# Weight quantisation of the scan loop moved from VectorE to GpSimd, and the front, the loads and the late stages put in another order

## Chip, cores and metric

The kernel runs on one core of a Trainium2 chip. The metric is the device time of one execution in microseconds; the median of three runs of the kernel before is 413.77 us.

## What is computed

Two layers, each a mixer and a mixture of experts, over x of shape (4, 256, 256), 1024 tokens of 256. In the code of the reference, cut:

```python
# layer 0: attention matrix from ctx, applied to normed x; then top-1 experts with capacity
energy = einsum('bnd,bmd->bnm', ctx @ Wq.T + bq, ctx @ Wk.T + bk)
x = x + einsum('bln,bmn->blm', layernorm(x), softmax(energy))
x = x + top1_experts(layernorm(x), gate, wi, wo)        # 8 experts, 160 slots, gelu, f32
# layer 1: state-space mixer with 16 states, a scan over 256 positions
for t: state = state * exp(d_t * A) + (d_t * u_t) * B_t;  y_t = sum(state * C_t)
x = x + (y + D * u) * silu(layernorm(x))
# then top-2 experts with rows and weights quantised in blocks of 32 (mxfp8), and a shared expert
q = clip(xb / scale, -448, 448).astype(float8_e4m3fn) * scale
```

The second layer's mixer takes its input from ctx, so its loop runs beside the first layer's experts. The expert weights `w13` and `w2` are quantised in the kernel too. For them `scale` is a power of two from the block's largest value, and the rounding to the fp8 grid is done by adding and subtracting a number that depends on the value's exponent.

## The kernel before

Five engines run five hand-written programs (`@block.tensor`, `scalar`, `vector`, `gpsimd`, `sync`), which meet only at semaphores; each engine does its program in order. There is no planner at run time; the order of each queue is what the source says.

**Front** (0 to 85 us): loads; queries, keys, energies and softmax; normalisation of x (`moments`, `normed`); the mixed rows added to x; second normalisation; TensorE's transposed token rows (`gate_rows`) and the gate products (line 612), which VectorE turns into slot numbers; GpSimd scatters the rows to `dispatched` by eight indirect DMAs (line 1684). For the mixer, `projection`, `last_tap` and `other_taps` make u, `input_states(h)` makes B and C for half h of the batch (`split_input_states` splits them in three bf16 parts), and `step_sizes(h)` with `take_step_sizes(h)`, an exponential, an addition of 1 (line 1363) and a logarithm make `delta`. ScalarE's copy `sel` (line 882) makes the selector by which TensorE spreads B and C.

**Loop** (85 to 262 us): 32 steps, two halves of 16 states. In a step s VectorE does `read(s-1)` and `drive(s+1)`, each with one operand in PSUM, and `scan(s)`, whose two operands are in SBUF. ScalarE makes the decays (line 921), TensorE spreads B and C (line 572), sums the products (line 581) and does the first layer's experts in between (lines 668 and 681).

**Weight pairs**: twelve pieces of the second layer's weights, 128 x 1024, of which 0 to 2 are quantised in the front, 3 to 9 in the loop, one every four steps from step 2 on, and 10 and 11 after it. Pair j passes: largest value and scales (`weight_scales`, VectorE), scaling (`weight_scaled`, GpSimd, line 1650), exponent mask and grid (`weight_grids`, VectorE, lines 1247 and 1249), addition of the grid (`weight_on_grid`, GpSimd, line 1655), subtraction (`weight_off_grid`, GpSimd, line 1661), clip (`weight_clip`, VectorE, line 1255), scaling back (`weight_restored`, GpSimd, line 1667), transposes (TensorE, line 509) and a copy (ScalarE, line 937). In the loop GpSimd waits for the scan of step `begun(j) + 2` ahead of the subtraction, and VectorE clips after the scan of step `begun(j) + 3`.

**After the loop**: gate, third normalisation, routing to 40 units of 64 rows, quantising of the chosen rows in chunks (`XCHUNKS`), scattered by GpSimd (line 1719, 16 indirect DMAs), loaded by SP, six units of expert work, scattered back (line 1741), loaded again and added. TensorE's `unused_products` (line 607) fill its time ahead of the first transposes.

Of the kernel before, what the change touches and what calls it, by code (L numbers as in the profile page):

```python
# [10 lines left out]
ALU = mybir.AluOpType  # L11
# [3 lines left out]
P = 128  # L15
# [4 lines left out]
QMAX = 448.0  # L20
# [29 lines left out]
def xattn_moe_ssm_moe(nc, a, out):  # L50
# [35 lines left out]
    with ExitStack() as ctx:  # L86
# [172 lines left out]
        XCHUNKS = [1] + [2] * ((TT - 2) // 2) + [1]  # L259
# [33 lines left out]
        def values(i):  # L293
# [22 lines left out]
            "ctx", "x", "wqk", "bqk", "ipw", "cw", "cb", "xpw", "dtw", "dtb", "alog", "dcol", "gw", "ebias", "sw")}  # L316
# [57 lines left out]
        LOOP_LAST = PAIRS_W - WLATE - 1  # L374
        SLOTS_PE = (E0 + 1) * IC
# [34 lines left out]
        def _(pe):  # L410
# [108 lines left out]

            pe.wait_ge(ld["xpw"], 16)  # L520
# [11 lines left out]
            projection(0, 0)  # L532
            projection(1, 0)
# [29 lines left out]
            input_states(0)  # L563
            step_sizes(0)
            for b in range(B):
                gate_rows(b)
# [67 lines left out]
            step_sizes(1)  # L634
            pe.wait_ge(hot_ready, 1)
            ranks(early_v.take(pe, "rank0"), hotb, False).then_inc(early_v.filled, 1)
            input_states(1)
# [212 lines left out]
            for k in range(NU + 2):  # L850
# [7 lines left out]
                if k >= NU:  # L858
                    pe.wait_ge(up_v.emptied, NU - 1)
                    pe.wait_ge(up_g.emptied, len(up_g.turn) - 1)  # L860
                    shared(k - NU)
# [5 lines left out]
            shared(2)  # L867
            shared(3)
# [3 lines left out]
        def _(act):  # L872
# [8 lines left out]
            act.wait_ge(fold_ready, 1)  # L881
            nc.scalar.copy(sel[:], fold[:].unsqueeze(2).to_broadcast([96, 32, P])).then_inc(sel_ready, 1)
# [57 lines left out]
            soft(0)  # L940
            soft(1)
            K40 = DR + 2 * NS
# [7 lines left out]
            act.wait_ge(ld["cb"], 16)  # L950
            act.wait_ge(ld["cw"], 16)
            last_tap(0, 0)
            last_tap(1, 0)
# [9 lines left out]
            take_lnxT(3)  # L963
            take_attT(2)
# [17 lines left out]
            take_step_sizes(0)  # L982
            for b in range(B):
                nc.scalar.copy(tokT[:, :, b * S:(b + 1) * S], four(empty(early_a, f"tokT{b}"))).then_inc(early_a.emptied, 1)
            take_w(1, early_a)
            take_step_sizes(1)
# [142 lines left out]
        def _(dve):  # L1129
# [110 lines left out]
            def weight_grids(j):  # L1240
# [6 lines left out]
                v.tensor_scalar(m.bitcast(U16), high, EXP_MASK_HIGH, None, ALU.bitwise_and).then_inc(wgrid_step, 1)  # L1247
                dve.wait_ge(wgrid_step, j + 1)
# [36 lines left out]
            dve.wait_ge(ld["x"], 16)  # L1285
# [6 lines left out]
            normed()  # L1292
            normalize(0)
            normalize(1)
# [584 lines left out]
```

## Time and profile before

| | us |
|---|---|
| median of 3 runs (lowest, highest) | 413.77 (412.15, 415.24) |
| the profiled execution | 414.24 |
| its span | 412.1 |
| VectorE busy in the span | 352.0 (85%) |
| TensorE busy in the span | 286.1 (69%) |
| GpSimd busy in the span | 177.8 (43%) |
| ScalarE busy in the span | 176.1 (43%) |
| mean granted clock of TensorE | 0.825 of 2.4 GHz |

The span is the time between the first and the last instruction of the profiled execution; the 2.1 us to its own time lie around it. The shares are means over stages with different limits, so the stages have to be looked at one by one.

### The profile page before, as it was taken

Reading aid. Unit: us, or ns where it says so; the run is one execution under the profiler, and the core shown is the slowest. Engines: PE = TensorE matmul, PEld = TensorE weight load, DVE = VectorE, ACT = ScalarE, POOL = GpSimd, SP = SyncE. Lnnn points to the kernel's source line nnn. Section 1 sums busy time; section 2 is a strip of 40 time slices with the busy share of each in tenths; the row PEclk is TensorE's granted clock in tenths of the full one; section 3 lists DMA queues with packets and bytes.
Section 4 is the critical chain, followed back from the end, with each engine's and each line's share of the span. In section 5 each row is a group of like instructions: output and inputs, shape, how many; then the busy total and the mean of one; then the engine's idle time right before and its main releaser. Section 6 shows DMA issues by size and latency. Waiting matters only on the chain. (4 is left out here: it accounts for less than half of the span.)

```text
span 412.1 us, 5270 instructions
## 1 busy us (share of the span) xinstructions
PE 286.1 (69%) x1750; PEld 219.5 (53%) x1750; DVE 352.0 (85%) x543; ACT 176.1 (43%) x280; POOL 177.8 (43%) x125
## 2 busy tenths in 40 slices
PE   4966989125979979979898743566690077785850
PEld 3545484003769978979898622535340035563640
DVE  0999944999999997999899999998899947989725
ACT  5665237470863572784386610215014015433310
POOL 3352652831434342332334481335027781357750
PEclk9996955555699998999999965598596569999895
DMA  7998000142104661754431040020001131001218
GB/s 187 349 346 174 1 0 2 64 132 84 54 0 153 205 225 56 256 204 132 177 113 63 31 127 26 1 78 0 2 13 39 39 104 38 2 21 62 90 52 289
DMA packets 36203, 41.09 MB, mean 100 GB/s; under 512 B 4120, under 2 KB 31825, under 8 KB 36178
## 3 DMA queue, kind: packets, MB, share of 16 engines
q1 hardware_dynamic: 33938, 35.51, 27.5%
q0 software_dynamic: 2240, 5.26, 3.8%
q8 instruction: 15, 0.25, 0.2%
q14 instruction: 10, 0.08, 0.1%
HBM read 31.56 MB, written 9.72 MB: 100 GB/s over the span
## 5 line engine op out<-in xcount | busy, mean ns | idle before, releaser
L1271 DVE TENSOR_TENSOR_SCAN early<-early 128x1024 f32<-128x1024 f32 x27 | 61.7, 2283 | 0.0
L572 PE MATMUL psum<-bc,sel 96*128 96x512 bf16 x64 | 27.6, 441 | 36.7 <-DVE early L1278 20.2
L668 PE MATMUL psum<-xdT,ring 128*128 128x160 f32 x256 | 46.3, 308 | 4.5 <-ACT hT L1004 4.4
L681 PE MATMUL psum<-hT,ring 128*128 128x160 f32 x256 | 45.8, 304 | 2.6 <-ACT xdT L1008 2.4
L581 PE MATMUL psum<-identf,early 128*128 128x128 f32 x256 | 39.8, 307 | 5.9 <-DVE early L1278 5.9
L668 PEld LDWEIGHTS psum<-xdT,ring 128*128 128x128 f32 x256 | 40.5, 197 | 6.1 <-ACT hT L1004 4.8
L1278 DVE TENSOR_TENSOR early<-psum,early 128x1024 f32<-128x1024 f32 x32 | 38.7, 1210 | 5.8 <-PE psum L581 5.0
L581 PEld LDWEIGHTS psum<-identf,early 128*128 128x128 f32 x256 | 35.8, 161 | 10.3 <-DVE early L1278 6.3
L681 PEld LDWEIGHTS psum<-hT,ring 128*128 128x128 f32 x256 | 38.8, 193 | 3.9 <-ACT w13T L937 2.8
L1263 DVE TENSOR_TENSOR early<-psum,du 128x1024 f32<-128x1024 f32 x32 | 38.8, 1214 | 0.0
L1655 POOL TENSOR_TENSOR wv<-wv,wm 128x1024 f32<-128x1024 f32 x10 | 21.3, 2134 | 40.1 <-DVE wm L1249 35.9
L921 ACT ACTIVATE early<-delta,aneg 128x510 f32<-128x510 f32 x54 | 34.4, 708 | 3.8 <-DVE spare L1376 3.7
L1667 POOL TENSOR_TENSOR wqb<-wm,wsc 128x1024 bf16<-128x1024 bf16 x10 | 19.1, 1912 | 29.5 <-DVE wm L1255 29.5
L1004 ACT ACTIVATE hT<-psum 128x480 f32<-128x480 f32 (+1 forms) x24 | 12.6, 527 | 41.5 <-PE psum L668 41.4
L1719 POOL DMA_INDIRECT routed<-early,dest_u x16 | 19.8, 1237 | 24.3 <-DVE early L1535 20.6
L572 PEld LDWEIGHTS psum<-bc,sel 96*128 96x128 bf16 x64 | 6.4, 101 | 44.1 <-DVE early L1278 23.2
L1661 POOL TENSOR_TENSOR wm<-wv,wm 128x1024 bf16<-128x1024 f32 x10 | 21.3, 2134 | 15.1 <-issue 7.6
L1741 POOL DMA_INDIRECT chosen_out<-delta,out_row x20 | 23.0, 1150 | 7.7 <-issue 5.7
L802 PE MATMUL psum<-w13T,xdT 128*128 x160 | 23.0, 291 | 3.5 <-ACT xdT L1100 2.0
L1650 POOL TENSOR_TENSOR wv<-wraw,wsc 128x1024 f32<-128x1024 f32 x6 | 11.5, 1913 | 28.9 <-DVE wsc L1232 28.9
L607 PE MATMUL psum<-sel,onesb 96*128 96x512 bf16 x38 | 10.8, 445 | 18.6 <-DVE ring L1541 18.6
L802 PEld LDWEIGHTS psum<-w13T,xdT 128*128 128x128 bf16 x160 | 15.9, 100 | 9.8 <-issue 4.2
(272 smaller groups left out, 656.0 us busy)
## 6 DMA issues: line engine op xcount, KB each, us to landing
ring<-in_L_ffn_wi_dram SPq DMA_DIRECT2D x8, 1024.0 KB, 8.2
ring<-in_L_ffn_wo_dram SPq DMA_DIRECT2D x8, 1024.0 KB, 6.7
wraw<-in_L_ffn_w_dram SPq DMA_DIRECT2D x7, 512.0 KB, 3.7
early<-in_L_ffn_w_dram SPq DMA_DIRECT2D x5, 512.0 KB, 4.4
ring<-chosen_out SPq DMA_DIRECT2D x8, 256.0 KB, 4.5
routed<-zeros SPq DMA_DIRECT2D x1, 1290.0 KB, 15.5
dispatched<-zeros SPq DMA_DIRECT2D x1, 1280.0 KB, 14.3
expert_rows<-erow SPq DMA_DIRECT2D x5, 256.0 KB, 2.3
```

Of the source, the lines that this page charges most:

```text
L572: nc.tensor.matmul(bank, sel[:, n if which == "B" else NS + n, :], bc3[:, h * HALF:(h + 1) * HALF], start=True, stop=True).then_inc(bc_v.f ...
L581: mm = nc.tensor.matmul(ssm_yT[:, b, o:o + P], rows_c[:, c, b * L + lt * P:b * L + (lt + 1) * P], identf[:], start=first and lt == 0 and c ...
L668: mm = nc.tensor.matmul(hidden.bank[:, j * CAP:(j + 1) * CAP], ring_wi[e % 2][:, c, i * P:(i + 1) * P], xdT[:, c, e * CAP:(e + 1) * CAP], ...
L681: mm = nc.tensor.matmul(outputs.bank[:, c * CAP:(c + 1) * CAP], ring_wo[e % 2][:, k, c * P:(c + 1) * P], hT[:, e % 2, k, :], start=(k == 0 ...
L802: mm = nc.tensor.matmul(out_[:, t * HID:(t + 1) * HID], xrT[i % 2][:, 2 * p + t, c, q, :], w13T[:, bass.ds(e, 1), c, cols], start=(q == 0 ...
L921: nc.scalar.activation(dst[:, :, 1:L], src[:, :, 1:L], ACT.Exp, scale=aneg[:, c, n:n + 1]).then_inc(dA_ready, 1)
L1263: v.tensor_tensor(dbu[s % 2], b_spread, half(du, h), ALU.mult).then_inc(bc_v.emptied, 1)
L1271: v.tensor_tensor_scan(flat(hst[s % 2]), flat(dA[s % NDA]), flat(dbu[s % 2]), 0.0, ALU.mult, ALU.add).then_inc(scan_done, 1)
L1278: v.tensor_tensor(prod[s % 2], c_spread, hst[s % 2], ALU.mult).then_inc(bc_v.emptied, 1)
L1655: link(g.tensor_tensor(val, val, m, ALU.add))
L1661: g.tensor_tensor(w_low[own(j)], val, m, ALU.subtract).then_inc(wr_ready, 1)
L1741: g.indirect_dma_start(out=rout, out_offset=bass.IndirectOffsetOnAxis(ap=out_row[:, tile:tile + 1], axis=0), in_=ro[(i - 1) % 2][:, t * H: ...
```

## The change

For the pairs 3 to 9 (`LOOP_PAIRS`) the grid (maximum and product) and the clip (minimum and maximum) are instructions of GpSimd, the mask stays on VectorE; GpSimd's wait for the scan ahead of the subtraction is gone, so that mask, grid, addition, subtraction, clip and scaling back follow each other. Pair 9 is scaled back right behind its subtraction. Around this, several orders differ: the loads of x (four in place of one, further ahead) and of weights; ScalarE's `sel` copy and `last_tap`; VectorE's scales, grids and softmax scalings in the front; `projection`, `input_states(1)`, `step_sizes` and `gate_rows` on TensorE, with what belongs to them on ScalarE and VectorE; pair 11's scales; the chunks (2,2,2,1,1 in place of 1,2,2,2,1); the shared expert's last products.

```diff
-        XCHUNKS = [1] + [2] * ((TT - 2) // 2) + [1]
+        XCHUNKS = [2] * ((TT - 2) // 2) + [1, 1]
+        LOOP_PAIRS = range(WEARLY, LOOP_LAST + 1)
 # TensorE
+            projection(0, 0)
+            projection(1, 0)
             pe.wait_ge(ld["xpw"], 16)
...
-            projection(0, 0)
-            projection(1, 0)
             input_states(0)
+            input_states(1)
+            gate_rows(0)
+            gate_rows(1)
             step_sizes(0)
-            for b in range(B):
-                gate_rows(b)
+            gate_rows(2)
+            gate_rows(3)
+            step_sizes(1)
...
             weights_transposed(1, early_a)
-            step_sizes(1)
             pe.wait_ge(hot_ready, 1)
             ranks(early_v.take(pe, "rank0"), hotb, False).then_inc(early_v.filled, 1)
-            input_states(1)
...
-                    shared(k - NU)
+                    if k == NU:
+                        shared(0)
...
-            shared(2)
-            shared(3)
+            for b in range(1, B):
+                shared(b)
 # ScalarE
-            act.wait_ge(fold_ready, 1)
-            nc.scalar.copy(sel[:], ...).then_inc(sel_ready, 1)
...
             soft(0)
+            act.wait_ge(ld["cb"], 16)
+            act.wait_ge(ld["cw"], 16)
+            last_tap(0, 0)
             soft(1)
+            last_tap(1, 0)
...
             take_lnxT(3)
+            act.wait_ge(fold_ready, 1)
+            nc.scalar.copy(sel[:], ...).then_inc(sel_ready, 1)
             take_attT(2)
...
-            take_step_sizes(0)
             for b in range(B):
+                if b == 2:
+                    take_step_sizes(0)
                 nc.scalar.copy(tokT[...], four(empty(early_a, f"tokT{b}"))).then_inc(early_a.emptied, 1)
+            take_step_sizes(1)
             take_w(1, early_a)
-            take_step_sizes(1)
 # VectorE: the front is now
+            for t in range(TT):
+                if t % 2 == 0:
+                    dve.wait_ge(ld_x[t // 2], 16)
                 ins = statistics(t)
             moments(ins)
             weight_scales(0)
+            normed()
             row_max(0)
             row_max(1)
+            weight_grids(0)
             normalize(0)
             dve.wait_ge(ld["cw"], 16)
             other_taps(0, 0, 1)
+            normalize(1)
             row_max(2)
             row_max(3)
+            weight_clip(0)
             other_taps(1, 0, 2)
             normalize(2)
             normalize(3)
+            weight_scales(1)
             other_taps(0, 1, 3)
             other_taps(1, 1, 4)
             weight_grids(1)
...
             weight_grids(2)
+            split_input_states(1).then_inc(bc_ready, 1)
...
             v.tensor_tensor(sh, lg, wide(top), ALU.subtract).then_inc(shift_ready, 1)
+            dve.wait_ge(w_ready, 1)
+            dve.wait_ge(first_a.emptied, first_a.count("dt11"))
+            v.tensor_scalar(delta[:], pw[:], 1.0, None, ALU.add).then_inc(w1_ready, 1)
...
             weight_clip(2)
-            split_input_states(1).then_inc(bc_ready, 1)
-            dve.wait_ge(w_ready, 1)
-            dve.wait_ge(first_a.emptied, first_a.count("dt11"))
-            v.tensor_scalar(delta[:], pw[:], 1.0, None, ALU.add).then_inc(w1_ready, 1)
 # VectorE: weight_grids, the loop, behind it
+                if j in LOOP_PAIRS:
+                    return
                 dve.wait_ge(wgrid_step, j + 1)
                 v.tensor_scalar(m, m, QSUB, QGRID, ALU.max, ALU.mult).then_inc(wm_ready, 1)
...
-                if rounded is not None:
-                    weight_clip(rounded)
...
-            weight_clip(LOOP_LAST)
             normed()
+            weight_scales(PAIRS_W - 1)
...
-            weight_scales(PAIRS_W - 1)
 # GpSimd
             def weight_on_grid(j):
+                if j in LOOP_PAIRS:
+                    pool.wait_ge(wgrid_step, j + 1)
+                    g.tensor_scalar(m, m, QSUB, QGRID, ALU.max, ALU.mult).then_inc(wm_ready, 1)
                 pool.wait_ge(wm_ready, j + 1)
                 link(g.tensor_tensor(val, val, m, ALU.add))
...
                 g.tensor_tensor(w_low[own(j)], val, m, ALU.subtract).then_inc(wr_ready, 1)
+                if j in LOOP_PAIRS:
+                    pool.wait_ge(wr_ready, j + 1)
+                    g.tensor_scalar(w_low[own(j)], w_low[own(j)], QMAX, -QMAX, ALU.min, ALU.max).then_inc(wclip_ready, 1)
...
                 weight_on_grid(j)
-                pool.wait_ge(scan_done, begun(j) + 3)
                 weight_off_grid(j)
...
             weight_off_grid(LOOP_LAST)
+            weight_restored(LOOP_LAST)
             inverse_root(3)
...
-            weight_restored(LOOP_LAST)
 # SP
+            for b in range(B):
+                sp.dma_start(x[:, 2 * b:2 * b + 2, :], x_rows[:, 2 * b:2 * b + 2, :]).then_inc(ld_x[b], 16)
             (the two bqk loads)
+            sp.dma_start(wraws[0]..., w13_rows[0]).then_inc(ld_w[0], 16)
             (ipw, cw)
-            sp.dma_start(x[:], rows(a["x"])).then_inc(ld["x"], 16)
...
-            weight_pair(0)
-            for e in range(2):
-                first_weights(e)
-                second_weights(e)
             (zeros to dispatched)
             weight_pair(1)
+            first_weights(0)
+            second_weights(0)
+            weight_pair(2)
+            weight_pair(3)
+            first_weights(1)
+            second_weights(1)
             (zeros to routed)
-            weight_pair(2)
-            weight_pair(3)
```

## Rows read from the trace of the kernel before

**Rows 1.** Busy time by stretch: length, each engine's busy us, clock, DMA share, GB/s.

```profile
core 0: us, PE busy (x) PEld busy (x) DVE busy (x) ACT busy (x) POOL busy (x), PEclk, DMA share, GB/s
56.00:58.00 2.00, 2.00 (x11) 2.00 (x11) 0.52 (x2) 0.00 (x0) 1.49 (x1) 0.50 0.00 0
...
123.00:222.00 99.00, 90.57 (x670) 85.92 (x671) 93.52 (x85) 58.29 (x83) 35.55 (x18) 0.98 0.48 163
222.00:262.00 40.00, 21.66 (x133) 17.46 (x132) 39.43 (x53) 11.21 (x17) 18.74 (x12) 0.74 0.17 53
```

**Rows 2.** VectorE's line of time, front: start us, us, instruction, [idle before].

```profile
10.40 2.71 DVE L1152 BATCH_NORM_STATS2 st<-x_rows 128x6 f32<-128x256 f32 x8 [10.40 <-DMA x_rows<-in_x_dram]
...
31.61 2.34 DVE L1197 TENSOR_SCALAR early<-early,rsum 128x256 f32<-128x256 f32 x2
...
73.63 1.21 DVE L1363 TENSOR_SCALAR delta<-hT 128x2048 f32<-128x2048 f32 x1
...
84.93 2.36 DVE L1263 TENSOR_TENSOR early<-psum,du 128x1024 f32<-128x1024 f32 x2
```

**Rows 3.** GpSimd's line of time, front, same columns.

```profile
2.07 0.30 POOL L1625 MEMSET zeros<- 128x256 f32 x1
...
31.63 1.91 POOL L1650 TENSOR_TENSOR wv<-wraw,wsc 128x1024 f32<-128x1024 f32 x1 [0.83 <-DVE wsc L1232]
```

**Rows 4.** TensorE's line of time, front, and the second gate.

```profile
47.10 1.96 PE L480 MATMUL psum<-u,xpT 128*96 128x512 f32 x4
...
53.25 1.94 PE L560 MATMUL psum<-identf,tok 128*128 128x128 f32 x8 [1.25 <-ACT early L984]
54.98 6.84 PE L612 MATMUL psum<-gwT,early 128*128 128x8 f32 x32
...
280.75 3.64 PE L612 MATMUL psum<-gwT,early 128*128 128x8 f32 x32
```

**Rows 5.** ScalarE's line of time, front.

```profile
3.24 3.60 ACT L882 COPY sel<-fold 96x4096 bf16<-96x4096 bf16 x1 [1.18 <-POOL fold L1629]
...
35.16 0.59 ACT L906 COPY early<-psum 128x512 f32<-128x512 f32 x1 [5.18 <-PE psum L462]
...
69.01 1.91 ACT L988 ACTIVATE hT<-hT 128x2048 f32<-128x2048 f32 x1
```

**Rows 6.** VectorE's line of time, loop, weight pair 3.

```profile
105.62 0.43 DVE L1249 TENSOR_SCALAR wm<-wm 128x1024 bf16<-128x1024 bf16 x1
106.09 1.23 DVE L1278 TENSOR_TENSOR early<-psum,early 128x1024 f32<-128x1024 f32 x1
...
108.36 2.28 DVE L1271 TENSOR_TENSOR_SCAN early<-early 128x1024 f32<-128x1024 f32 x1
...
113.01 2.43 DVE L1271 TENSOR_TENSOR_SCAN early<-spare,early 128x1024 f32<-128x1024 f32 x1
115.36 0.39 DVE L1255 TENSOR_SCALAR wm<-wm 128x1024 bf16<-128x1024 bf16 x1
```

**Rows 7.** VectorE's waits over the span: total us, times, longest.

```profile
DVE early L1278 <- PE psum L581: 5.0, 3, 2.6
```

**Rows 8.** GpSimd's line of time, loop, weight pair 3.

```profile
106.13 2.14 POOL L1655 TENSOR_TENSOR wv<-wv,wm 128x1024 f32<-128x1024 f32 x1 [3.53 <-DVE wm L1249]
111.14 2.15 POOL L1661 TENSOR_TENSOR wm<-wv,wm 128x1024 bf16<-128x1024 f32 x1 [2.88 <-issue]
```

**Rows 9.** VectorE's line of time behind the loop.

```profile
284.11 1.22 DVE L1216 TENSOR_REDUCE wsc<-wraw 128x32 f32<-128x1024 f32 x1 [1.46 <-POOL wqb L1667]
...
286.55 1.64 DVE L1453 TENSOR_SCALAR r<-r 128x64 f32<-128x64 f32 x1 [0.32 <-ACT r L1069]
```

**Rows 10.** GpSimd's line of time, same stretch.

```profile
286.23 1.91 POOL L1650 TENSOR_TENSOR ring<-wraw,wsc 128x1024 f32<-128x1024 f32 x1 [2.22 <-DVE wsc L1232]
```

**Rows 11.** TensorE and GpSimd ahead of the routed units.

```profile
328.70 5.71 PE L607 MATMUL psum<-sel,onesb 96*128 96x512 bf16 x16 [18.64 <-DVE ring L1541]
335.82 0.40 PE L794 MATMUL psum<-identb,u 128*128 128x128 bf16 x4 [1.40 <-DMA u<-routed]
...
330.23 2.00 POOL L1719 DMA_INDIRECT routed<-early,dest_u  x1 [0.30 <-issue]
```

More of the change, by code:

```diff
@@ L315, in xattn_moe_ssm_moe @@
         ld = {n: sem("ld_" + n) for n in (
-            "ctx", "x", "wqk", "bqk", "ipw", "cw", "cb", "xpw", "dtw", "dtb", "alog", "dcol", "gw", "ebias", "sw")}
+            "ctx", "wqk", "bqk", "ipw", "cw", "cb", "xpw", "dtw", "dtb", "alog", "dcol", "gw", "ebias", "sw")}
+        ld_x = [sem(f"ld_x{b}") for b in range(B)]
         ld_wi, ld_wo = [sem(f"ld_wi{i}") for i in range(2)], [sem(f"ld_wo{i}") for i in range(2)]
@@ L878, in four @@
                 return bank.rearrange("p (c t) -> p c t", c=HC)
-            act.wait_ge(fold_ready, 1)
-            nc.scalar.copy(sel[:], fold[:].unsqueeze(2).to_broadcast([96, 32, P])).then_inc(sel_ready, 1)
             for g in range(2):
@@ L949, in _ @@
             nc.scalar.copy(dtwT, src[0:DR, 112:112 + DI]).then_inc(first_a.emptied, 1)
[L950 to L953, printed above, removed]
             take_lnxT(0)
@@ L963, in _ @@
             take_lnxT(3)
+            act.wait_ge(fold_ready, 1)
+            nc.scalar.copy(sel[:], fold[:].unsqueeze(2).to_broadcast([96, 32, P])).then_inc(sel_ready, 1)
             take_attT(2)
@@ L1283, in take_first_sums @@
                 v.tensor_copy(half(u, 0), ssm_yT).then_inc(y_ready, 1)
-            dve.wait_ge(ld["x"], 16)
             for t in range(TT):
+                if t % 2 == 0:
+                    dve.wait_ge(ld_x[t // 2], 16)
                 ins = statistics(t)
@@ L1289, in _ @@
             weight_scales(0)
+            normed()
             row_max(0)
             row_max(1)
-            normed()
+            weight_grids(0)
             normalize(0)
-            normalize(1)
-            weight_grids(0)
             dve.wait_ge(ld["cw"], 16)
             other_taps(0, 0, 1)
+            normalize(1)
             row_max(2)
             row_max(3)
+            weight_clip(0)
             other_taps(1, 0, 2)
-            weight_clip(0)
-            weight_scales(1)
             normalize(2)
             normalize(3)
+            weight_scales(1)
             other_taps(0, 1, 3)
@@ L1394, in _ @@
             for s in range(STEPS + 1):
-                new, scaled, rounded = begins_at(s), begins_at(s - 1), begins_at(s - 3)
-                if rounded == LOOP_LAST:
-                    rounded = None
+                new, scaled = begins_at(s), begins_at(s - 1)
                 if s >= 1:
@@ L1750, in _ @@
                 sp.dma_start(wqk[:, j, :], a[f"L0_xattn_W{n}"]).then_inc(ld["wqk"], 16)
+            x_rows = rows(a["x"])
+            for b in range(B):
+                sp.dma_start(x[:, 2 * b:2 * b + 2, :], x_rows[:, 2 * b:2 * b + 2, :]).then_inc(ld_x[b], 16)
             for j, n in enumerate(("q", "k")):
                 sp.dma_start(bqk[:, j:j + 1], a[f"L0_xattn_b{n}"].rearrange("(p o) -> p o", o=1)).then_inc(ld["bqk"], 16)
+            sp.dma_start(wraws[0].rearrange("p (q d) -> p q d", q=4), w13_rows[0]).then_inc(ld_w[0], 16)
             sp.dma_start(ipw, a["L1_xattn_in_proj_w"].rearrange("(c p) d -> p c d", p=P)).then_inc(ld["ipw"], 16)
             sp.dma_start(cw[:], a["L1_xattn_conv_w"].rearrange("(c p) k -> p c k", p=P)).then_inc(ld["cw"], 16)
-            sp.dma_start(x[:], rows(a["x"])).then_inc(ld["x"], 16)
             sp.dma_start(cb[:], col(a["L1_xattn_conv_b"])).then_inc(ld["cb"], 16)
```

## The prediction

> **What bounds the kernel now.** I read the stage table first, then VectorE's own line of time through front, loop and end, then the other engines beside the places where VectorE stands still, then the list of waits. In the stage table [rows 1] look at two things. From 123 to 222 TensorE and VectorE are both nearly full (90.6 and 93.5 of 99 us), and the waits list says which one leads: VectorE waits 5.0 us for TensorE's sums of states, in three places [rows 7], so TensorE sets that stretch. From 222 to 262 VectorE is busy 39.4 of 40 and TensorE half: there every VectorE instruction is path. The loop before 123 is the same. In the front the granted clock is the third thing: 0.50, the 1.2 GHz level, at 56 to 58 [rows 1], under the gate products.
>
> Before the loop one chain counts: attention, second normalisation, TensorE's gate products (54.98 to 61.82) [rows 4], VectorE's routing, the step sizes, and the first scan's input at 84.93 [rows 2]. I call 61.82 G. GpSimd's big elementwise operations (2.1 us) hold VectorE up where they meet the wrong instruction. VectorE's two normalising instructions at 31.61 take until 33.95, since GpSimd multiplies from 31.63 to 33.54 [rows 2, 3]; a small one at 286.55 ends at 288.19, GpSimd's multiply beside it at 288.14 [rows 9, 10]. A scan is touched in one place only: 2.43 us at 113.01 against 2.28 at 108.36, where GpSimd's subtraction runs from 111.14 to 113.29 [rows 6, 8]. Elsewhere GpSimd's loop work stands between scans, beside read and drive, which take one operand from PSUM.
>
> **The change part by part.**
>
> *Loads.* The rows of x come in four loads and four places earlier in SP's queue; VectorE now waits 10.40 us for them [rows 2]. Six of its eight statistics no longer follow the whole load (three quarters of 2.71, 2.0 us); the earlier place I put at 0.7, between 0 and 1.9. What is late next is the attention energy, which comes from ctx and doesn't move, so most of the 2.7 is slack for what is put ahead of it. Weight pair 0 lands earlier, expert 1's weights later, behind pairs 2 and 3; the first are wanted only in the loop, and I count nothing.
>
> *Front order.* The first softmax scaling now stands right behind pair 0's grid, which starts GpSimd's addition (2.1 us), so it will be blocked as at 31.61; the block there (1.9) goes, as pair 1's scales come later. These cancel. ScalarE's copy of the selector (3.60) moves from the start, where nothing was due, into its hole of 5.18 us ahead of the third attention transpose [rows 5]. It fits only if that transpose comes no more than 5.18 - 3.60 = 1.6 us earlier. So the attention moves by -1.6 and no more; bounds 0 and -3.
>
> *TensorE ahead of the gate.* The second half's input states and step sizes go ahead of the gate products. Each is four products of 512 columns; the input states of the first half took 1.96 at full clock [rows 4], so +3.9. TensorE's idle 1.25 at 53.25 [rows 4] is filled: -1.25. The gate products start at 54.98 - 1.6 + 3.9 - 1.25 = 56.0. They took 6.84 at the lower level and the same 32 took 3.64 at 280.75 [rows 4]. The level fell around that idle; with it filled I take the higher, so G becomes 59.7, or 62.9 at the lower.
>
> *Gate to loop.* Today 84.93 - 61.82 = 23.1. VectorE's 1 + exp(-|.|) stands at G + 11.8 (73.63) [rows 2], behind step sizes, input states and their splitting. In the changed order the exponential follows only pair 1's transposes and copy. ScalarE's exponential itself is 1.91 [rows 5]; with transposes, copy and table load I put its end at G + 5.0, estimated, 4 to 7. Then 1.2 for the addition, 1.8 for rank sums and clip 2 that now stand behind it, and the 10.1 that today lies between the addition's end and 84.93: 18.1. The loop starts at 59.7 + 18.1 = 77.8, **-7.1**. The cover is the dispatch: slot numbers come about when they did, and the rows read back must be there after the first four steps. I take that as held; if it is gone, the loop's gain is given back there, at worst all 7.1.
>
> *Loop.* Each of pairs 3 to 8 takes 0.43 (grid) and 0.39 (clip) from VectorE [rows 6]: -0.82. GpSimd gets both, and its wait for the scan goes. Their price on GpSimd no row shows. GpSimd's memset of 256 columns took 0.30 [rows 3], so 1024 columns at four times that 1.2, with the fixed part counted four times; the two-input operation, 2.14 [rows 8], is the upper end and VectorE's own 0.43 the lower. I take 1.2: like the memset it has fewer than two streams to read. GpSimd then runs grid and addition from the mask's release: 0.08 + 1.2 + 0.08 + 2.14 = 3.5 us, where read and drive between two scans leave 2.27 (106.09 to 108.36). The next scan is held for 1.23. The subtraction waits in turn for that scan and then fits. The clip follows just as the next scan is due; whichever starts first: 1.2 or 0, I take 0.6. In sum 1.83 - 0.82 = +1.0 a pair. Queued behind the held scan on VectorE are read, drive and all later steps; TensorE waits for its sums. Pairs 3 and 8 lie where VectorE leads: +2.0. Pairs 4 to 7 cost 4.0, under the 5.0 of waiting [rows 7]: nothing; without that cover 4.0. Pair 9 loses its grid only: -0.4. **Sum +1.6**, bounds -2.1 (no holding) and +15.6 (below).
>
> The Trainium skill, SBUF — State Buffer, section Who interferes with whom, has GpSimd and a VectorE instruction with two SBUF inputs block one another for a whole instruction; a scan is one, and the 0.15 us above is all that this trace shows of it. By that rule the holds are as counted; without it the second rival is the case. The GPSIMD Engine Reference, section 3.1, gives 1.03 cycles an element for short one-input bodies, an estimate of 0.88 us here, and with it the sum would be 404.1; no run here shows it.
>
> *End of the loop to the routing.* Pair 9's restoring and pair 11's scales go ahead of the row maxima. The 1.46 wait at 284.11 goes [rows 9]. The new scales' small instructions meet GpSimd's 1.91 multiply after their 1.2 reduction: +0.7. The multiply of pair 11 no longer meets the one at 286.55, which lost 1.4 [rows 9, 10]; the clip ahead of the normalisation goes, 0.3. **-2.4**, bounds -1 and -3.
>
> *Chunks 2,2,2,1,1.* VectorE's work is the same. GpSimd's scatters end the stage: six of them now follow the fourth chunk, in future four follow the third and four more after, so the last ends some 1.4 before 332.23 (330.23 + 2.00) [rows 11]. The next limit is TensorE's filler, which ends at 334.41 (328.70 + 5.71) while the rows start it at 335.82: **-1.3**, bounds 0 and -1.4. The later shared products leave GpSimd's last scatters where they are: 0, bounds -0.5 and 0.5.
>
> The profiled execution took 414.24, 412.1 span and 2.1 around it, 0.1% above the median 413.77. Sum: -7.1 + 1.6 - 2.4 - 1.3 = -9.2, so **405.0 us**.
>
> **The rivals.**
>
> *TensorE stays at the lower level* (1.2 GHz) through the moved products: for it speaks that the level was low from 54 to 70 with TensorE busy; against, that the idle ahead is filled. The gate alone costs 3.2, with the two moved sets 3.9 more, so 408.2 to 412.1, centre 410. A lost dispatch cover ends in the same band.
>
> *Scans are not held*, since almost no row shows it: the loop is -2.1 instead of +1.6, so 401.3.
>
> *GpSimd's new instructions are as slow as its two-input ones* and the scans lose each race. Then addition and clip each hold a scan for 2.1: 4.3 - 0.8 = 3.5 a pair, +7.0 for pairs 3 and 8, 14.0 - 5.0 for pairs 4 to 7, -0.4, so +15.6 in the loop and **419.0**, slower than before. It decides from a hold of 3.5 a pair: 6 x 2.7 - 5.4 is the 10.8 gained elsewhere. For it: GpSimd is everywhere slower than VectorE on like work. Against: one input, two bytes an element.
>
> *The change doesn't do what it says* isn't a case: the instructions move by their queues.
>
> **How the numbers follow.** Forecast 0.44 (402.5 to 409), lower level 0.24, no holding 0.14, slow GpSimd 0.18 (413 to 420). The range 400.5 to 416 leaves out the far half of the last and little below. A change of under 1%, 4.1 us, can hardly be told from none here; below 409.6 lie the forecast but for 0.02, the second rival and a tenth of the first: faster 0.58, same 0.26, slower 0.16.
>
> **What would show it.** The first scan's input near 77.8; 32 gate products in 3.6 or 6.8 us; GpSimd's grid and clip rows near 1.2 us; in the loop scans of 3 to 4 us in place of 2.28 where an addition runs, twice a pair at most; VectorE's waits for TensorE in the loop shrinking from 5.0; no 1.46 gap before the routing; the filler running up to the first transposes. It is wrong if scans lose more than 3.5 a pair, if TensorE is the loop's bound up to its end, or if the second normalisation is not earlier at all.

## The result, and the profile after

| | before | after |
|---|---|---|
| median, us | 413.99 (4 runs, 412.15 to 415.24) | 408.66 (4 runs, 408.12 to 409.57) |
| the profiled execution; its span | 414.24; 412.1 | 409.57; 407.8 |
| ratio of after to before | | 0.9877 (95%: 0.9835 to 0.9919) |

The change makes the kernel 1.2% faster, 5.3 us, where 405.0 was forecast. Ratios here and below leave disturbed runs out, medians of the experiments don't. The span is 4.3 us shorter in the two profiles. It divides so, in us (the marks are VectorE's first scan input, the normalisation ahead of the mixer's gate, the first chunk of routed rows, TensorE's first transposes of those rows, and the end):

| stretch | before | after | difference | forecast |
|---|---|---|---|---|
| start to first scan's input | 84.9 | 82.7 | -2.2 | -7.1 |
| loop, to the normalisation ahead of the mixer's gate | 178.0 | 179.5 | +1.4 | +1.6 |
| to the first chunk of routed rows | 36.9 | 35.6 | -1.2 | -2.4 |
| to the first transposes | 36.0 | 34.8 | -1.3 | -1.3 |
| to the end | 76.3 | 75.3 | -1.0 | 0 |

**The front.** VectorE's line of time in the kernel after (start us, us, instruction, in brackets the idle time before it and what ended it) answers to [rows 2]:

```profile
6.49 0.75 DVE L1158 BATCH_NORM_STATS2 st<-x_rows 128x6 f32<-128x256 f32 x2 [6.49 <-DMA x_rows<-in_x_dram]
...
19.31 4.45 DVE L1203 TENSOR_SCALAR early<-early,rsum 128x256 f32<-128x256 f32 x2
...
50.30 2.59 DVE L1171 TENSOR_SCALAR tok<-x_rows,mv,rstd 128x256 f32<-128x256 f32 x8
...
68.37 1.23 DVE L1360 TENSOR_SCALAR delta<-hT 128x2048 f32<-128x2048 f32 x1 [3.19 <-ACT hT L994]
...
71.68 1.61 DVE L1377 TENSOR_TENSOR w<-r,r 128x8 f32<-128x8 f32 x1
...
82.70 2.36 DVE L1271 TENSOR_TENSOR early<-psum,du 128x1024 f32<-128x1024 f32 x2
```

x arrives 3.9 us earlier, and by 50.30 this is gone. The largest single loss is the softmax scaling at 19.31: two small instructions, which take 0.6 together elsewhere, end at 23.76. GpSimd's line of time says why: pair 0's addition and subtraction lie beside all of it, and pair 2's scaling back lies beside the instruction at 71.68, whose like takes 0.17 elsewhere.

```profile
19.28 2.12 POOL L1662 TENSOR_TENSOR wv<-wv,wm 128x1024 f32<-128x1024 f32 x1 [4.43 <-DVE wm L1257]
21.48 2.13 POOL L1668 TENSOR_TENSOR wm<-wv,wm 128x1024 bf16<-128x1024 f32 x1
...
71.36 1.91 POOL L1677 TENSOR_TENSOR wqb<-wm,wsc 128x1024 bf16<-128x1024 bf16 x1 [9.38 <-DVE wm L1263]
```

**TensorE's gate products** (its line of time, and the stage table with busy us of each engine, granted clock, DMA share and GB/s) answer to [rows 1, 4]:

```profile
57.50 5.71 PE L618 MATMUL psum<-gwT,early 128*128 128x8 f32 x32
```

```profile
54.00:56.00 2.00, 2.00 (x11) 1.15 (x10) 1.90 (x4) 2.00 (x4) 0.88 (x1) 1.00 0.00 0
56.00:58.00 2.00, 2.00 (x9) 0.88 (x7) 1.93 (x4) 2.00 (x5) 0.41 (x1) 1.00 0.00 0
58.00:60.00 2.00, 2.00 (x15) 2.00 (x15) 1.93 (x3) 1.52 (x3) 1.92 (x2) 0.73 0.00 0
60.00:62.00 2.00, 2.00 (x12) 2.00 (x11) 1.97 (x1) 0.00 (x0) 1.98 (x1) 0.50 0.00 0
```

The idle time ahead of the gate is filled, TensorE is busy all 2.00 us of every row, and its granted clock falls from 1.00 (2.4 GHz) to 0.50 (1.2 GHz) all the same.

**The loop, pair 3**, on VectorE and on GpSimd (beside [rows 6, 8]):

```profile
102.71 0.67 DVE L1253 TENSOR_SCALAR wm<-wv 128x1024 uint16<-128x1024 uint16 x1
...
105.56 2.28 DVE L1279 TENSOR_TENSOR_SCAN early<-early 128x1024 f32<-128x1024 f32 x1
...
110.21 3.93 DVE L1279 TENSOR_TENSOR_SCAN early<-spare,early 128x1024 f32<-128x1024 f32 x1
```

```profile
103.47 3.66 POOL L1660 TENSOR_SCALAR wm<-wm 128x1024 bf16<-128x1024 bf16 x1 [3.08 <-DVE wm L1253]
107.22 2.57 POOL L1662 TENSOR_TENSOR wv<-wv,wm 128x1024 f32<-128x1024 f32 x1
109.86 2.14 POOL L1668 TENSOR_TENSOR wm<-wv,wm 128x1024 bf16<-128x1024 f32 x1
112.08 2.89 POOL L1671 TENSOR_SCALAR wm<-wm 128x1024 bf16<-128x1024 bf16 x1
115.06 1.91 POOL L1677 TENSOR_TENSOR wqb<-wm,wsc 128x1024 bf16<-128x1024 bf16 x1
```

The grid takes 3.66 and ends beside the scan at 105.56, which stays at 2.28. The addition starts beside the end of that scan and takes 0.45 longer than its 2.12. The subtraction starts 0.35 ahead of the next scan and holds it: 3.93. The clip, which takes 1.04 when nothing hinders it, waits for that scan. Of the 32 scans four take 3.9 like this one and one, at pair 8, 3.18. VectorE's waits for TensorE's sums shrink from 5.0 [rows 7] to

```profile
DVE early L1286 <- PE psum L587: 3.6, 3, 1.7
```

**Behind the loop**, GpSimd and VectorE (beside [rows 9]): pair 9's grid alone is 3.64, so its scaling back meets the variance instruction, which takes 1.82 (0.17 without a neighbour), and the reciprocal root for the normalisation behind the mixer's gate waits for that.

```profile
264.91 3.64 POOL L1660 TENSOR_SCALAR wm<-wm 128x1024 bf16<-128x1024 bf16 x1 [4.26 <-DVE tok L1171]
...
273.06 1.04 POOL L1671 TENSOR_SCALAR wm<-wm 128x1024 bf16<-128x1024 bf16 x1
274.18 1.91 POOL L1677 TENSOR_TENSOR wqb<-wm,wsc 128x1024 bf16<-128x1024 bf16 x1
```

```profile
274.30 1.82 DVE L1165 TENSOR_SCALAR vare<-mv 128x8 f32<-128x8 f32 x1
...
297.78 1.28 DVE L1528 TENSOR_TENSOR wraw<-tok,du 128x512 f32<-128x512 f32 x2
```

The last scatter and TensorE's filler, beside [rows 11]: the scatters now end at 328.07, and the filler runs up to the first transposes.

```profile
326.70 1.37 POOL L1728 DMA_INDIRECT routed<-early,dest_u  x1 [0.30 <-issue]
```

```profile
326.25 6.44 PE L613 MATMUL psum<-sel,onesb 96*128 96x512 bf16 x16 [19.38 <-DVE ring L1545]
332.53 0.39 PE L798 MATMUL psum<-identb,u 128*128 128x128 bf16 x4
```

### The profile page after: what moved, and what is told of

It is laid out like the page before. It is cut to its first block and busy times, and to the rows that moved or that the text cites. A ratio compares the mean times of both kernels' runs of the same rounds, so it can differ in the third digit from the quotient of the medians.

```text
span 407.8 us, 5273 instructions
## 1 busy us (share of the span) xinstructions
PE 280.3 (69%) x1750; PEld 215.9 (53%) x1750; DVE 362.4 (89%) x529; ACT 175.8 (43%) x280; POOL 224.9 (55%) x139
## 5 line engine op out<-in xcount | busy, mean ns | idle before, releaser
L1279 DVE TENSOR_TENSOR_SCAN early<-early 128x1024 f32<-128x1024 f32 x27 | 65.9, 2441 | 0.0
L1660 POOL TENSOR_SCALAR wm<-wm 128x1024 bf16<-128x1024 bf16 x7 | 25.4, 3633 | 22.8 <-DVE wm L1253 18.5
L1728 POOL DMA_INDIRECT routed<-early,dest_u x16 | 18.4, 1148 | 24.5 <-DVE early L1539 20.2
L1662 POOL TENSOR_TENSOR wv<-wv,wm 128x1024 f32<-128x1024 f32 x10 | 24.0, 2403 | 11.2 <-DVE wm L1257 10.6
L806 PE MATMUL psum<-w13T,xdT 128*128 x160 | 21.8, 280 | 3.5 <-ACT xdT L1106 2.0
```

The costliest lines, as they stand in the source:

```text
L806: mm = nc.tensor.matmul(out_[:, t * HID:(t + 1) * HID], xrT[i % 2][:, 2 * p + t, c, q, :], w13T[:, bass.ds(e, 1), c, cols], start=(q == 0 ...
L1279: v.tensor_tensor_scan(flat(hst[s % 2]), flat(dA[s % NDA]), flat(dbu[s % 2]), 0.0, ALU.mult, ALU.add).then_inc(scan_done, 1)
L1660: g.tensor_scalar(m, m, QSUB, QGRID, ALU.max, ALU.mult).then_inc(wm_ready, 1)
L1662: link(g.tensor_tensor(val, val, m, ALU.add))
```

## The experiments

Each ratio is to the kernel before, measured beside the experiment on the same chip. The experiments 1 to 4, 5 to 8, 9 to 11 and 12 ran on four different chips, so a difference of medians across these groups says less than one within a group.

**The three parts, each alone.** The loop's move in the kernel before; the change without the loop's move; and the late part in the kernel before.

```diff
 # e1_loop_alone, in the kernel before; e2_rest_alone takes the same lines out of the kernel after,
 # and there pair 9 is scaled back behind the last reciprocal root, not ahead of it
+                if j in LOOP_PAIRS:
+                    pool.wait_ge(wgrid_step, j + 1)
+                    g.tensor_scalar(m, m, QSUB, QGRID, ALU.max, ALU.mult).then_inc(wm_ready, 1)
...
+                    g.tensor_scalar(w_low[own(j)], w_low[own(j)], QMAX, -QMAX, ALU.min, ALU.max).then_inc(wclip_ready, 1)
...
-                pool.wait_ge(scan_done, begun(j) + 3)
```

```diff
 # e3_late_alone
-        XCHUNKS = [1] + [2] * ((TT - 2) // 2) + [1]
+        XCHUNKS = [2] * ((TT - 2) // 2) + [1, 1]
 (pair 11's scales behind normed(), weight_restored(LOOP_LAST) ahead of weight_scaled(late[0]), shared(1) to shared(3) last)
```

> The kernel before with the loop's part of the change alone: pairs 3 to 9 get grid and clip on GpSimd, the subtraction follows the addition with no wait for the scan; front, loads and late stages stay as they were. Theory A (the move itself costs: in the changed kernel the loop from the first scan's input to the third normalisation was 1.4 us longer, and one scan a pair was held 1.65 us by the subtraction): slower by 1.4 to 3, 415.4 to 417, with scans of 3.9 us once a pair. Theory B (the move pays, since VectorE loses 0.8 us of work a pair, and the 1.4 came from the loop starting earlier against the same experts): 411 to 413.5.

Measured: 413.25 against 413.97 for the kernel before, ratio 0.9979 (0.9942 to 1.0016): no difference that shows. Theory A's +1.4 to +3 is refuted, though its held scans are there (3.92 to 3.93 four times, 3.17 once).

> The changed kernel with the loop as before: grid and clip on VectorE, the subtraction behind the scan of step begun + 2; front, loads, gate order and late stages as changed (pair 9 scaled back behind the third reciprocal root, ahead of pair 10's scaling). Theory A: the loop's 1.4 comes back, and pair 9's 3.64 us grid leaves the end of the loop: 406 to 407.5. Theory B (the loop's move brings a part of the gain): 409.5 to 412.

Measured: 410.77, ratio 0.9922 (0.9889 to 0.9955). Theory A's 406 to 407.5 is missed, the time lies in theory B's range. The trace gives the loop 179.7 us (82.50 to 262.20) with the old order too, against 178.0 in the profile of before: the +1.4 of the two first profiles is no more than one execution differs from another.

> The kernel before with the late part alone: chunks 2,2,2,1,1, pair 11's scales behind the third normalisation, pair 9 scaled back ahead of pair 10's scaling, the shared expert's later products at the end. Theory A (most of the gain is made behind the loop: 1.2 up to the first chunk, 1.3 in the scatters, 1.0 behind them): faster by 3 to 4, 410 to 411. Theory B (behind the loop only the chunks' 1.3 is new, and the rest is the earlier start handed on): 412.3 to 413.

Measured: 412.04, ratio 0.9888 (0.9827 to 0.9949); too wide to choose. Its trace chooses: from the first chunk to the first transposes 34.8 us, as in the kernel after, against 36.0 before. So the late part brings these 1.2 to 1.3 without the front and the loop. Up to the first chunk it is 36.3 against 36.9, and behind the transposes 76.1 against 76.3, so of theory A's three parts the trace shows little but the scatters'.

**The block on the softmax scaling.**

```diff
 # e4_softmax_ahead, in the kernel after
-            weight_grids(0)
             normalize(0)
+            normalize(1)
+            weight_grids(0)
             dve.wait_ge(ld["cw"], 16)
             other_taps(0, 0, 1)
-            normalize(1)
```

> The changed kernel with one edit: the first two softmax scalings of VectorE stand ahead of pair 0's mask and grid, and not behind them, so that GpSimd's addition and subtraction no longer start just before the first of them. Theory A (that instruction's 4.45 us, against 0.6 unhindered, is what gave the front's gain back): the second normalisation 2 to 3 us earlier than 50.30, and 405.5 to 407. Theory B (ScalarE's selector copy of 3.6 us ahead of the last attention transposes, or the lower clock level, gave it back): the second normalisation within 0.5 of 50.30, and 408.2 to 409.2.

Measured: 407.93, ratio 0.9853 (0.9807 to 0.9899). In VectorE's line of time the scaling takes 0.62, and the normalisation starts at 47.33:

```profile
19.39 0.62 DVE L1203 TENSOR_SCALAR early<-early,rsum 128x256 f32<-128x256 f32 x2
...
47.33 2.58 DVE L1171 TENSOR_SCALAR tok<-x_rows,mv,rstd 128x256 f32<-128x256 f32 x8
```

That is 3.0 earlier than in the profile of after, but two more kernels with the front of after (the second, and the sixth below) have 48.83 and 47.95, so 0.6 to 3.0. The block is shown. Of the time it gives back about 0.7, the difference of the medians, which is less than the interval can carry; 407.93 lies between the ranges of the two theories. The first scan's input comes at 81.79: TensorE's gate products, now at the lower level throughout, took 7.00 from 55.31. The level fell ahead of them this time, and again with TensorE busy all of the row:

```profile
52.00:54.00 2.00, 2.00 (x7) 0.99 (x6) 1.90 (x4) 2.00 (x5) 0.00 (x0) 0.79 0.13 28
```

**What the loop waits for.** In the kernel after, ScalarE's exponential of the step sizes starts at 66.43, behind its copy of pair 1's transposes, for which it waits 4.58 us: TensorE makes them after the gate. The inputs of the exponential are complete at 59.5.

```profile
64.11 1.01 ACT L940 COPY w13T<-psum 128x1024 bf16<-128x1024 bf16 x1 [4.58 <-PE psum L511]
...
66.43 1.91 ACT L994 ACTIVATE hT<-hT 128x2048 f32<-128x2048 f32 x1
```

```diff
 # e5_exp_ahead, on top of e4_softmax_ahead
             take_step_sizes(1)
-            take_w(1, early_a)
             (exponential)
-            (gate's exponential)
             (logarithm)
+            take_w(1, early_a)
+            (gate's exponential)
 # VectorE: the addition of 1 and weight_clip(2) ahead of the gate's copy
```

> The changed kernel with the softmax scalings ahead (as in the experiment of that name), and with ScalarE's exponential and logarithm of the step sizes ahead of its copy of pair 1's transposes, the addition of 1 and pair 2's clip on VectorE ahead of the gate's copy. Theory A (the time from the gate products to the loop is set by the exponential, which waits on ScalarE behind the copy of transposes that TensorE makes only after the gate): the exponential ends near 60 and not at 67.4, the addition falls into VectorE's 2.3 us of waiting for the gate, the first scan's input comes at 78.3 to 79 and not 81.8, and the time is 404.3 to 405.6. Theory B (an earlier start is given back in the loop, since TensorE's sums set its first two thirds, or the rows read back come too late): the loop grows by 2 to 3 us, and the time is 407 to 408.

Measured: 404.71, ratio 0.9783 (0.9727 to 0.9838). Theory A holds. ScalarE, then VectorE:

```profile
57.66 1.91 ACT L993 ACTIVATE hT<-hT 128x2048 f32<-128x2048 f32 x1
```

```profile
60.21 1.21 DVE L1339 TENSOR_SCALAR delta<-hT 128x2048 f32<-128x2048 f32 x1
...
77.35 2.36 DVE L1271 TENSOR_TENSOR early<-psum,du 128x1024 f32<-128x1024 f32 x2
...
256.79 2.65 DVE L1171 TENSOR_SCALAR tok<-x_rows,mv,rstd 128x256 f32<-128x256 f32 x8
```

The loop starts 4.4 us earlier than in the fourth experiment. Of this 0.9 lies ahead of the gate products, which the edit doesn't touch; from their end to the loop it is 15.9 in place of 19.5. The loop takes 179.4 us, so an earlier start is handed on to the end.

**One wait put back, and the selector copy moved.**

```diff
 # e6_scan_wait_back, in the kernel after
                 weight_on_grid(j)
+                pool.wait_ge(scan_done, begun(j) + 3)
                 weight_off_grid(j)
 # e7_selector_copy_late, in the kernel after
-            nc.scalar.copy(sel[:], ...)     (behind take_lnxT(3))
+            nc.scalar.copy(sel[:], ...)     (behind the two take_dtlo)
```

> The changed kernel with one line put back: in the loop GpSimd waits for the scan of step begun + 2 ahead of the subtraction (grid and clip stay on GpSimd). Theory A (the subtraction, started while a scan is due, is what holds one scan a pair): all scans near 2.28 us, VectorE's own work in the loop 4 to 6 us less than in the changed kernel; where TensorE's sums set the pace nothing comes of it, at pairs 3 and 8 some 1 to 2.5 us: 406.2 to 407.7. Theory B (TensorE's sums set the loop nearly to its end): 408.3 to 409. Theory C (the clip, now later, meets the next scan and holds that): 409.5 or more.

Measured: 409.28, ratio 0.9895 (0.9841 to 0.995), with the same held scans (3.91 to 3.94 four times, 3.18 once). The expectation was misconceived: at 109.86 the scan that is waited for is already over, so the line changes nothing, and 408.66 and 409.28 are two measurements of one kernel in effect. All three theories stay untested by it.

> The changed kernel with one step moved: ScalarE's selector copy (3.6 us) stands behind the two copies of the step sizes' inputs at 48, and no longer ahead of the third attention transpose's copy. Theory A (VectorE is the front's path, by GpSimd's blocks on its softmax scalings): the second normalisation at most 0.5 earlier than with the copy in place, 408.2 to 409. Theory B (the copy is in the path, since TensorE waits 2.2 us for ScalarE's copy behind it): the second normalisation 1 to 2.2 earlier, 406.8 to 407.8.

Measured: 408.68, ratio 0.9883 (0.9827 to 0.994), the second normalisation at 48.43, between the 47.95 and the 50.30 that it has with the copy in place. The time is theory A's: no cost of ScalarE's copy shows.

**GpSimd's forms by themselves.** Here x is copied to the output and nothing else of the reference is computed.

> Not the kernel: x is copied to the output and nothing of the reference is computed. GpSimd runs eleven elementwise forms on 128 x 1024 three times each: by itself, started just behind a VectorE scan of 128 x 1024 in float, and just ahead of one. The forms: the grid (maximum, product) and the clip (minimum, maximum) as in the loop, variants of them with other constants, the other order, one operation, float in place of bf16, and the two-input addition, subtraction and product. Theory A (the price is the form's own, and what excludes a scan is the form): grid 3.6 and clip 1.04 by itself; the scan beside the grid stays at 2.28, beside addition and subtraction it is up to 2.1 longer, and the clip waits for the scan or the scan for it. Theory B (the grid's 3.63 us in the loop comes from traffic beside it): near 1.2 by itself.

Measured, GpSimd's line of time: grid (L34), clip (L35), grid with other constants (L36), product alone (L38), addition (L42), subtraction (L43), first by themselves, then the grid and the subtraction behind a scan:

```profile
6.32 3.62 POOL L34 TENSOR_SCALAR grid<-grid 128x1024 bf16<-128x1024 bf16 x1 [1.08 <-DVE s L76]
10.02 1.04 POOL L35 TENSOR_SCALAR low<-low 128x1024 bf16<-128x1024 bf16 x1
11.14 3.62 POOL L36 TENSOR_SCALAR grid<-grid 128x1024 bf16<-128x1024 bf16 x1
...
18.57 2.77 POOL L38 TENSOR_SCALAR grid<-grid 128x1024 bf16<-128x1024 bf16 x1
...
29.11 2.12 POOL L42 TENSOR_TENSOR val<-val,grid 128x1024 f32<-128x1024 f32 x1
...
35.99 5.48 POOL L34 TENSOR_SCALAR grid<-grid 128x1024 bf16<-128x1024 bf16 x1 [0.37 <-DVE tick L82]
...
118.99 3.97 POOL L43 TENSOR_TENSOR low<-val,grid 128x1024 bf16<-128x1024 f32 x1 [2.42 <-DVE tick L82]
```

VectorE's scans, each started just after GpSimd's instruction: the clip, the grid of L36, the subtraction.

```profile
51.34 3.11 DVE L89 TENSOR_TENSOR_SCAN s<-s 128x1024 f32<-128x1024 f32 x1 [0.26 <-POOL tock L67]
...
60.66 3.11 DVE L89 TENSOR_TENSOR_SCAN s<-s 128x1024 f32<-128x1024 f32 x1 [0.25 <-POOL tock L67]
...
123.41 4.19 DVE L89 TENSOR_TENSOR_SCAN s<-s 128x1024 f32<-128x1024 f32 x1 [0.25 <-POOL tock L67]
```

Theory A's price holds: it is the form's own. The subtraction holds a scan for 1.9 of its own 2.12, and waits for one that started first (3.97). The grid, too, waits for a scan that started first (5.48). Started ahead of the scan, grid and clip both hold it for only 0.83, where theory A had no hold by the grid. For the clip that is most of its 1.04; the grid goes on for 2.8 us with the scan beside it. In the loop, at 103.47, the grid has run for 2.1 us when the scan starts, and there the scan is not held at all.

**The hold taken away.**

```diff
 # e9_subtraction_later, on top of e5_exp_ahead
                 weight_on_grid(j)
+                pool.wait_ge(scan_done, begun(j) + 4)
                 weight_off_grid(j)
```

> The kernel with the exponential ahead, and one wait added: in the loop GpSimd's subtraction waits for the scan of step begun + 3 (the one that it held in the changed kernel), so it starts beside read and drive. Putting back the wait for the scan of step begun + 2 was no change in fact, since grid and addition end behind that scan anyway. Theory A (the held scan is path at pairs 3 and 8, where VectorE sets the pace): no scan near 3.9 us any more, 1.65 and 0.9 us gained, 402.0 to 403.2. Theory B (TensorE's sums set the whole loop): no 3.9 us scan, VectorE's waits for TensorE longer by as much, 404.2 to 405.2. Theory C (the clip, now just ahead of the next scan, holds that by 0.83 as it did by itself): scans of 3.1, half the gain, 403.2 to 404.2.

Measured: 408.33, ratio 0.9844 (0.979 to 0.9898), 3.6 above the kernel without the line. No scan is near 3.9 (30 of 32 are at most 2.31), and none of the theories foresaw what came. GpSimd, then VectorE:

```profile
107.48 2.14 POOL L1668 TENSOR_TENSOR wm<-wv,wm 128x1024 bf16<-128x1024 f32 x1 [2.84 <-issue]
109.70 1.04 POOL L1671 TENSOR_SCALAR wm<-wm 128x1024 bf16<-128x1024 bf16 x1
110.82 4.00 POOL L1677 TENSOR_TENSOR wqb<-wm,wsc 128x1024 bf16<-128x1024 bf16 x1
```

```profile
113.03 1.82 DVE L1228 TENSOR_SCALAR wsc<-wsc 128x32 int32<-128x32 int32 x1
```

The scaling back now waits for the scan and then blocks a small instruction right behind it, 1.82 in place of 0.15, in four of the six pairs: there the 1.65 has moved, not gone. VectorE waits 6.5 us for TensorE's sums in place of 3.6, and the loop is 182.4 in place of 179.4. In this profile TensorE had 0.53 of the clock from 100 to 104 and 0.67 from 116 to 120, where the kernel without the line had 1.00 in both; but the other five executions took as long at a mean clock of 0.826 to 0.831 against this one's 0.808. Why TensorE comes later stays open.

**What the loop's move is worth.**

```diff
 # e10_loop_as_before, on top of e5_exp_ahead: the loop's lines of the first experiment taken out,
 # pair 9's clip on VectorE ahead of normed()
 # e11_last_grid_vector, on top of e5_exp_ahead
-                if j in LOOP_PAIRS:
+                if j in LOOP_PAIRS and j != LOOP_LAST:
                     (the grid on GpSimd; the return on VectorE ahead of the grid)
 # e12_clip_nine_alone: e11 with pairs 3 to 8 as before
```

> The kernel with the exponential ahead, and with the loop as before: grid and clip on VectorE, the subtraction behind the scan of step begun + 2, pair 9's clip ahead of the normalisation. Theory A (the loop's move is worth nothing that can be measured, since TensorE's sums set the pace in the middle and VectorE gives 0.8 and takes 1.65 at the two ends): loop 179.5 within 0.5, third normalisation up to 1 later, 404.5 to 406. Theory B (the move is worth 2 us, as the medians of the first call would have it): 406.3 to 408.

Measured: 405.25, ratio 0.9769 (0.9712 to 0.9826); 0.5 above the kernel with the move. The time is theory A's; the loop took 178.0, where it had 179.5 within 0.5.

> The kernel with the exponential ahead, and with pair 9's grid back on VectorE (clip and order as in the changed kernel). Theory A (GpSimd's 3.64 us grid ahead of pair 9's addition pushes its scaling back into the variance instruction, which takes 1.82 in place of 0.17 and delays the third normalisation): chain 3.6 earlier, the variance unblocked, 402.6 to 403.6. Theory B (the blocks only move to VectorE's products and statistics in the same stretch): 404.2 to 405.2.

Measured: 403.07, ratio 0.9714 (0.9661 to 0.9767), the fastest of all. Theory A, by GpSimd's and VectorE's lines:

```profile
265.11 1.04 POOL L1671 TENSOR_SCALAR wm<-wm 128x1024 bf16<-128x1024 bf16 x1
266.23 1.91 POOL L1677 TENSOR_TENSOR wqb<-wm,wsc 128x1024 bf16<-128x1024 bf16 x1
```

```profile
270.36 0.17 DVE L1165 TENSOR_SCALAR vare<-mv 128x8 f32<-128x8 f32 x1
...
272.40 2.58 DVE L1171 TENSOR_SCALAR tok<-x_rows,mv,rstd 128x256 f32<-128x256 f32 x8
```

From the normalisation ahead of the mixer's gate to the one behind it 14.5 us, against 15.8 without the edit. The tenth experiment, on the same chip and 2.2 us slower, has another block there: with pair 9 scaled back behind the last reciprocal root, the scaling back meets the normalisation itself, as in the second experiment.

```profile
270.26 4.25 DVE L1171 TENSOR_SCALAR tok<-x_rows,mv,rstd 128x256 f32<-128x256 f32 x8
```

From the normalisation ahead of the mixer's gate to the first chunk the tenth takes 36.2 us and the eleventh 34.3, which is most of the 2.2.

> The kernel with the exponential ahead and pair 9's grid on VectorE, with pairs 3 to 8 as before: grid and clip on VectorE, the subtraction behind the scan of step begun + 2. Of the loop's move only pair 9's clip stays on GpSimd. Theory A (the move of pairs 3 to 8 is worth nothing that can be measured): within 1.5 of the 403.07 of the kernel with the move, 402 to 404.5, with no scan near 3.9 us and VectorE's waits for TensorE's sums longer. Theory B (the move pays some 2 us): 405 to 406. Theory C (the held scans cost where VectorE sets the pace): 400.5 to 402.

Measured: 404.68, ratio 0.979 (0.9759 to 0.9821), 1.6 above the eleventh: between the theories, just outside A. No scan is over 2.42, and VectorE's waits for TensorE's sums are 6.7 in place of the eleventh's 3.0, as theory A said. From 80 to 262 us VectorE is busy 173.5 us in the twelfth and 177.2 in the eleventh: the 3.7 that it is held longer there, it waits less. Four pairs of kernels differ by the loop's move: the medians favour it each time, by 0.7, 2.1, 0.5 and 1.6. The intervals of the ratios overlap each time, and in the third pair the ratios have it the other way (0.9783 with the move, 0.9769 without). Only the first pair is on record as measured on one chip. The traces don't show a gain inside the loop: with the old order the loop took 178.0, 179.7, 179.7, 178.0 and 179.7 us, with the new one 179.5, 178.5, 179.4, 179.5, 179.5 and 180.3 (second to seventh, tenth to twelfth experiment, and the two first profiles). Behind the loop, up to the first chunk, the kernels with the move are shorter by 0.2, 0.5, 0.6 and 1.1 us. In the first three of these comparisons that is the stretch in which pair 9 is handled; in the last, where pair 9 is handled alike, 0.8 of the 1.1 is a wait for TensorE's second gate products. A gain of 0 to 2 us is what can be said; that pairs 3 to 8 bring any of it isn't shown.

## Why the prediction missed where it missed

The kernel became faster, as forecast, and 408.66 lies between 400.5 and 416. That range is wide, and the forecast itself was 3.7 us low. The steps on the front order, the clock under the gate products, and the price and place of the holds in the loop failed; in the loop the sum came near by luck.

**Front order: "These cancel" failed.** One block of 1.9 was to stand against one that goes. The scaling lost 3.8, as the subtraction follows the addition almost without a gap, and the fourth experiment shows 0.62 where neither is beside it. The second normalisation was to move by -1.6 and was at +1.1 in the profile; between executions it varies by some 2 us (48.83 and 47.95 with the same front), so the term is rather -0.2. A second normalisation that is not earlier at all was one of the prediction's own signs of being wrong. That ScalarE's selector copy fits into its new place held: no cost shows (seventh experiment).

**TensorE ahead of the gate: "with it filled I take the higher" failed.** What came is the first rival in part, whose band began at 408.2: in the profile the moved step sizes and input states ran at 1.00, and the gate products fell to the lower level. They took 5.71 in place of 3.64, in seven of the experiments 7.00, and in the last two 6.53 and 6.39. The level fell with no idle time ahead, so filling the idle time doesn't hold it up. Nor do the gate products start the fall, since in the fourth experiment it came ahead of them; what does stays open. The end of the gate came at 63.2, not 59.7: 2.7 from the normalisation, 2.1 from the products, less 1.2 since the sets ahead of them cost less than was counted.

**Gate to loop: the reading was right, the sum short by 1.4.** The exponential ended 5.1 after the gate, estimated 5.0. The 18.1 became 19.5, since pair 2's scaling back blocks a small instruction (1.61 for 0.17). What the reading overlooked is larger: the exponential needs nothing of the gate, and the copy ahead of it was the tie (fifth experiment: 3.6 us from the gate's end to the loop, 3.2 in the medians). The dispatch cover held, also with the loop starting at 77.35.

**Loop: a sum near the profile's by luck, of wrong terms.** The term that failed is the grid's price: 3.63 on GpSimd, above the upper bound of 2.14, where 1.2 was taken from a memset. The memset itself takes 0.95 at this size (eighth experiment), so it is the form that differs. The clip's 1.04 is near. "The next scan is held" by the addition failed: the long grid moves the addition behind the scan, and it is the subtraction that starts just ahead of the next one, 1.65 in place of 1.83 for addition and clip together. And +1.6 could not be seen in any comparison of times. The rival in which GpSimd loses each race needs 3.5 a pair; the measured hold is under half of that. The Trainium skill, SBUF — State Buffer, section Who interferes with whom, has a VectorE instruction with two SBUF inputs contend with a GpSimd instruction that reads SBUF, through a shared port pair that is an exclusive lock. Addition and subtraction agree by themselves (4.19 for a scan behind the subtraction, 3.97 for the subtraction behind a scan). The grid agrees behind a scan (5.48) and not ahead of one, where the scan is held 0.83 of its 3.62. The Trainium skill, GPSIMD Engine Reference, section 3.1, has 1.03 cycles an element, an estimate of 0.88 us for each of the two new instructions: 1.04 for the clip is near it, 3.62 for the grid is four times as long.

**End of the loop: -2.4 was -1.2.** The 1.46 us wait went as said, and from the normalisation behind the mixer's gate to the first chunk it is 2.5 us less. The missing 1.2 is the grid again: at 3.64 it pushes pair 9's scaling back into the variance instruction; with the grid on VectorE 1.3 come back (eleventh experiment).

**Chunks and shared products.** -1.3 was right in size and by its limit, the filler. The last 1.0 us was not predicted; in all profiles the end takes between 75.1 and 76.4, so it may be chance.

Together the misses make 4.9 late at the loop's start and 1.2 behind it, less 1.0 at the end and 0.2 in the loop. These are differences of two profiles. With the front as before the first scan's input comes at 84.8 and 84.9 (third experiment, before), with the changed front at 81.6 to 82.7 (second, sixth, after), so the front brought 2.1 to 3.3 of its 7.1 us. Its part alone was not run.

## What to carry to other kernels

Price an operation that changes engine by a row of that very form there, or measure it by itself: two operations that look alike on VectorE (0.43 and 0.39) were 3.6 and 1.04 on GpSimd, and the slow one did its harm at the end of the loop, not in it. Before moving work off an engine, ask what else orders the step that counts: here one copy, queued ahead of an exponential that needed nothing of it, was worth 3.2 us, against 0 to 2 for the loop's whole move. A hold that is taken from a long instruction may come back whole on a small one behind it (ninth experiment).

## What the hardware showed beyond that

On GpSimd, 128 x 1024: minimum and maximum together take 1.04 us, in bf16 and in float, a maximum or a product alone 2.77, maximum and product together 3.62 to 3.64, with two sets of constants, in either order of the two, in bf16 and in float; a two-input addition 2.12. A scan that came just behind one of the slow ones, in bf16, was held 0.83 us and then ran beside it. TensorE's granted clock fell to 0.50 in the middle of the gate products, with TensorE busy all of each two-us row from 44 on.
